# One VectorE wait moved ahead of the statistics, and TensorE's last residual and output products reordered

**Profile.** The page is one execution under the profiler, slowest core; times in us unless marked ns, Lnnn a source line. Parts: engine busy times, 40 slices in busy tenths (PEclk is TensorE's granted clock), DMA queues, the critical chain, the costliest instruction groups (busy, mean ns, idle before and its releaser), DMA issues.

```text
span 302.1 us, 14383 instructions
## 1 busy us (share of the span) xinstructions
PE 292.2 (97%) x5530; PEld 248.4 (82%) x5530; DVE 267.9 (89%) x637; ACT 237.1 (78%) x592; POOL 244.7 (81%) x248
## 2 busy tenths in 40 slices
PE   7989999999999999999999999999999999999985
PEld 6568887988788898889888898989888888887754
DVE  5899899899899999999999999999999797967773
ACT  1567689697879888888989798888989798876643
POOL 3276589799989989899999989899999979873560
PEclk9999999999999999999999999999999999999999
DMA  6971551608145270907254260907252341002024
GB/s 202 305 273 58 169 171 42 209 4 257 64 144 172 61 252 1 310 3 215 98 157 155 75 238 12 300 2 242 71 163 80 95 149 43 28 4 72 5 72 139
DMA packets 28445, 38.61 MB, mean 128 GB/s; under 512 B 2433, under 2 KB 20481, under 8 KB 28418
## 3 DMA queue, kind: packets, MB, share of 16 engines
q1 hardware_dynamic: 28000, 37.94, 38.6%
q10 hardware_dynamic: 418, 0.30, 0.3%
HBM read 29.80 MB, written 8.45 MB: 127 GB/s over the span
## 4 chain that ended last, share of the span: by engine, by line
PE 81%; DVE 6%; POOL 4%; DMA 3%; issue 3%; ACT 2%; POOLq 0%; SPq 0%; DVEq 0%; ACTq 0%
PE bv L1157 28%; PE bk L1157 27%; PE by L1157 13%; PE by L1242 4%; PE bv L1231 4%; PE by L1219 4%; DMA rows<-rows_dram 1%; DVE xstat L818 1%; DMA small<-in_columns_in 1%; POOL xt_raw L450 1%; POOL xt_raw L448 1%; ACT y_s L615 1%; POOL xr L488 1%; DVE ystat L1023 0%; DVE y_s L1014 0%
## 5 line engine op out<-in xcount | busy, mean ns | idle before, releaser
L661 ACT ACTIVATE k_t<-k_t,kmax 128x64 f32<-128x64 f32 x240 | 60.5, 337 | 5.3 <-DVE kmax L953 5.1
L479 POOL TENSOR_TENSOR x_all<-x_all,bo_all 128x1024 f32 (+1 forms) x16 | 40.1, 2507 | 0.2
L448 POOL TENSOR_TENSOR xt_raw<-xt_raw,rows 128x512 f32<-128x512 f32 x28 | 36.3, 1297 | 4.7 <-DMA rows<-rows_dram 4.7
L450 POOL TENSOR_TENSOR xt_raw<-xt_raw,rows 128x512 f32<-128x512 f32 x28 | 36.1, 1290 | 2.2
L439 POOL TENSOR_TENSOR h_lo<-h_s,h_hi 128x512 fp32r<-128x512 f32 x28 | 35.4, 1286 | 0.5 <-ACT h_hi L680 0.4
L289 POOL TENSOR_TENSOR z_s<-z_s,mod_shift 128x512 f32<-128x512 f32 x30 | 30.7, 1044 | 5.8 <-DVE z_s L967 5.6
L615 ACT ACTIVATE y_s<-y_s,yr 128x256 f32<-128x256 f32 x56 | 29.1, 592 | 5.1 <-POOL yr L471 5.1
L1157 PE MATMUL bv<-w_o_hi,h_hi 128*128 128x256 f32 x112 | 29.4, 285 | 0.0
L1157 PE MATMUL bv<-w_o_lo,h_hi 128*128 128x256 f32 x112 | 28.9, 280 | 0.0
L600 ACT ACTIVATE v_s<-bk,small 128x256 f32<-128x256 f32 x32 | 15.2, 474 | 17.4 <-PE bk L1157 16.1
L1157 PEld LDWEIGHTS by<-kv,q_t 32*64 32x64 f32 x2048 | 22.4, 130 | 6.5 <-issue 5.7
(11 more groups left out here) (171 smaller groups left out, 863.4 us busy)
## 6 DMA issues: line engine op xcount, KB each, us to landing
x_all<-in_x SPq DMA_DIRECT2D x15, 512.0 KB, 6.5
out<-x_all SPq DMA_DIRECT2D x15, 512.0 KB, 4.8
xt_raw<-in_x_t SPq DMA_DIRECT2D x14, 512.0 KB, 6.0
rows<-rows_dram SPq DMA_DIRECT2D x14, 512.0 KB, 4.2
off<-in_mask_rows SPq DMA_DIRECT2D x16, 256.0 KB, 6.0
rows_dram<-xr_rows SPq DMA_DIRECT2D x56, 1.0 KB
x_all<-in_x SPq DMA_DIRECT2D x2, 256.0 KB, 3.5
z_s<-in_w_emb SPq DMA_DIRECT2D x1, 512.0 KB, 7.3
```

The source lines that it names most:

```text
L448: nc.gpsimd.tensor_tensor(xc, xc, rows[:, parity, 0, :], ALU.mult).then_inc(xm_d, 1)
L450: nc.gpsimd.tensor_tensor(xc, xc, rows[:, parity, 1, :], ALU.add).then_inc(xs_d, 1)
L479: nc.gpsimd.tensor_tensor(xg, xg, bo_all[:, :].unsqueeze(1).broadcast_to([P, T, D]), ALU.add).then_inc(xb_d, 1)
L661: last = nc.scalar.activation(kk, kk, ACT.Exp, scale=-1.0, bias=kmax[:, c, n:n + 1])
```

**Old kernel.**

| what | before |
|---|---|
| time, median of 3 runs | 303.46 us (302.85 to 303.85) |
| the profiled execution | 303.85 us, span 302.1 us |
| TensorE busy | 292.2 us, 97% |
| VectorE busy | 267.9 us, 89% |
| GpSimd busy | 244.7 us, 81% |
| ScalarE busy | 237.1 us, 78% |
| chain that ended last | PE 81%, DVE 6%, POOL 4%, DMA 3%, issue 3%, ACT 2% |

**Computes.**

```python
xn = _ln(x, ln_w, ln_b)
q = xn @ Wq + bq
k = xn @ Wk + bk + (1.0 - src_mask) * -1000000.0
q = softmax(q.reshape(b, t, h, dh), axis=-1)        # 8 heads of 32
k = softmax(k.reshape(b, t, h, dh), axis=1)         # over the tokens
v = ((xn @ Wv + bv) * src_mask).reshape(b, t, h, dh)
att = einsum('bnhd,bnhl->bhdl', k, v)
y = einsum('bnhd,bhdl->bnhl', q, att).reshape(b, t, d)
scale, shift = split(silu(emb) @ W_emb + b_emb)     # per sequence
hh = _ln(y, ln2_w, ln2_b) * (1.0 + scale) + shift
return x + silu(hh) @ W_out + b_out
```

**Patch.** Three edits. On VectorE the wait for `xr_d` moves from `x_means` to `x_variances`, where it takes the place of the wait for `xmv_d`. On TensorE `late_out` makes the products of a token tile with high and then low parts before those of the next tile, where it made the high ones of both tiles first; the wait for the low parts comes once, after the first four products. In TensorE's tail the residual product of group M, half 0, moves from ahead of the first transposes of group L's y to behind the residuals of tiles 2 and 3.

```diff
@@ x_variances (VectorE)
-                wait(dve, xmv_d, 4 * g)
+                wait(dve, xr_d, 4 * g)
                 for t in tiles:
...
             def x_means(g):
-                wait(dve, xr_d, 4 * g)
                 for t in range(T):
                     wait_apart(dve, xstat_d, 4 * g + t + 1)
                     nc.vector.bn_aggr(xmv[:, t, :], xstat[:, t, :]).then_inc(xmv_d, 1)
@@ late_out (TensorE)
-                pe.wait_ge(hhi_d, 2 * M + 2)
-                for t in (2 * e, 2 * e + 1):
-                    dst = bv_[e][:, (t % 2) * D:(t % 2) * D + D]
-                    for c in range(C):
-                        mm(dst, h_hi_m[:, c, t * P:t * P + P], w_o_hi[:, c, :], False, False)
-                        mm(dst, h_hi_m[:, c, t * P:t * P + P], w_o_lo[:, c, :], False, False)
-                pe.wait_ge(hlo_d, 2 * M + 2)
-                for t in (2 * e, 2 * e + 1):
-                    dst = bv_[e][:, (t % 2) * D:(t % 2) * D + D]
-                    for c in range(C):
-                        last = mm(dst, h_lo_m[:, c, t * P:t * P + P], w_o_hi[:, c, :], False,
-                                  t == 2 * e + 1 and c == C - 1)
-                last.then_inc(o_d, 1)
+                if e == 0:
+                    pe.wait_ge(hhi_d, 2 * M + 2)
+                out_tiles(bv_[e], h_hi_m, h_lo_m, e,
+                          (lambda: pe.wait_ge(hlo_d, 2 * M + 2)) if e == 0 else None, False).then_inc(o_d, 1)
@@ tail (TensorE)
                 x_added(L, 0, bk_)
-                pe.wait_ge(res_d, 2 * (L - 2) + 2)
-                x_added(M, 0, bv_)
                 half_y_transposed(0)
                 pe.wait_ge(zs_d, 2 * M + 2)
                 x_added_tile(2, bk_[1])
                 x_added_tile(3, bt[0])
+                pe.wait_ge(res_d, 2 * (L - 2) + 2)
+                x_added(M, 0, bv_)
                 x_added(M, 1, bv_)
                 half_y_transposed(1)
                 late_out(0)
```

**Effect.** Run time went up by 0.68%.

The changed kernel takes 306.44 us (median of 12 runs, 304.46 to 309.35) against 303.50 us before (302.63 to 304.05 in 12 runs beside it). The ratio is 1.0068 with a 95% interval of 1.0046 to 1.0090, which is about 2.1 us more; it leaves out the two executions that lie over 1.5% above the fastest one (308.13 and 309.35 us). The median is higher than the ratio says because the runs of the changed kernel fall into two kinds. Of 36 recorded executions, 23 show a mean granted clock of TensorE of 0.997 or more and a mean time of 304.84 us; 13 show 0.987 to 0.994 and a mean of 306.98 us. Of the 12 runs behind the median 7 are of the second kind, of the other 24 only 6. The execution that was profiled took 304.73 us and is of the first kind.

What follows compares the result with a forecast made beforehand. TensorE was taken to bound the kernel from about 43 us to the last groups (292.2 us busy of 302.1). The sum 303.46 + 1.15 + 0.47 = 305.08 us gave a forecast of 305.0 us, range 304.1 to 305.7 us.

Steps and rivals of the forecast that it cites:

- the start: VectorE's statistics of group 3 begin later behind the moved wait; delay reaches TensorE's transposes at 43.24 us unabsorbed: +1.15 us.
- the tail: Group M's residual (half 0) leaves TensorE's idle time; second transposes start at 292.12 us instead of 291.65 us: +0.47 us.
- The other 15 groups: Later groups on VectorE: the transpose has already waited for the same semaphore count, so the moved wait is free, gains nothing.
- the strongest rival: One wait less per group shortens VectorE's loop by 0.1 us, slack hides the start: 302.3 us; faster 0.06.
- The order of the late products: Late products on TensorE want low parts after four products, not eight; low part ready 292.84 us, products end 293.0: no stall.

**Why the prediction was right, and where its steps missed.**

The forecast was 305.0 us, slower; measured was a ratio of 1.0068 (1.0046 to 1.0090), near 305.5 us. The main cause is that the change puts some 1.2 us of waiting (0.80 us and 0.40 us in the traces) onto TensorE's path in two places, the start and the tail, and neither is given back. Moving the wait alone gave 1.0065 (1.0040 to 1.0090), moving the residual product alone 1.0037 (1.0011 to 1.0063). The rest of the mean is for the most part a clock effect that the prediction did not have: the executions of the changed kernel at full clock have a mean of 304.84 us, 1.5 us above the 303.38 us of the 12 runs beside them, and the others add 0.8 us to the mean. The 0.3 us between 1.2 and 1.5 us is not resolved: at full clock the kernel before itself had a mean of 303.14 us in one series of runs and 303.74 us in another. That the number came out so close is in part luck: the sum took the start 0.35 us too large, and a clock effect of 0.8 us that it did not hold went the other way.

**The start, said to cost 1.15 us: right in VectorE's wait, too large for TensorE.** VectorE's statistics of group 3 used to run while GpSimd finished group 2's reciprocal deviations. With the wait ahead of them VectorE stood idle for 1.12 us, as forecast. The step that failed was that the whole delay would go through the scale rows' trip through memory to TensorE's transposes at 43 us, with nothing to absorb it. The trip became shorter: from the row transpose to GpSimd's scaling it took 34.48 - 28.09 = 6.39 us, where it had taken 33.26 - 26.44 = 6.82 us, so that the scaling was only 0.79 us late behind a row transpose that was 1.22 us late. This is not the chance of one pair of traces: five with the early wait for group 3 have 5.99 to 6.39 us, four without it 6.69 to 7.31 us. Why the trip is shorter is not shown. And the delay came to TensorE earlier, by a path that the prediction did not have: VectorE's maxima of k were late, ScalarE's exponentials and its copy of q behind them too, and TensorE stood idle for 0.87 us ahead of its y products, which started 0.94 us late at 32.72 us. In the kernel before it had no idle time there, but 0.18 us ahead of the transposes, and that gap took up part of the delay. What stayed on TensorE at the transposes was 0.80 us, not 1.15 us. Counted from VectorE's statistics of group 1, the transposes start after 29.48 us in the mean of the five traces and after 28.68 us in the mean of the four, again 0.80 us apart. In timed runs, moving the wait for group 3 alone gave 1.0024 (0.9998 to 1.0050), 0.7 us by its centre.

**The other 15 groups, said to be free and to bring nothing: right.** In the later groups the row transpose waits for the same count just before. With the wait moved for all groups but group 3 the kernel took 303.82 us against 303.75 us (1.0005, 0.9994 to 1.0017). That also ends the strongest rival, one wait less in each group of a loop in which VectorE is busy 89% of the span: the wait taken off VectorE gave TensorE nothing.

**The tail, said to cost 0.47 us: right, measured 0.40 us.** A residual product of 0.86 us sat in time in which TensorE waited for GpSimd, and was moved behind that time, ahead of transposes that had only 0.4 us to spare. They started 0.47 us later, and 0.40 us of it reached the last copy (14.01 us after VectorE's last reciprocal instead of 13.61 us). With the residual moved alone it was 14.04 us. Issued in both places, early and late, it was still 14.01 us.

**The order of the late products, said to make no new stall: right.** In the changed kernel four products start at 292.95 to 293.39 us and the low parts follow at 293.51 us without a pause. Made alone, the order does bring a pause of 0.27 us, but the kernel kept its time (1.0001, 0.9976 to 1.0026), since another of 0.20 us behind it went away.

**Missing from the sum: the granted clock.** In 13 of 36 executions of the changed kernel the mean clock was 0.987 to 0.994, and these took 306.98 us in the mean against 304.84 us: 2.1 us in 36% of the runs, 0.8 us of the mean time. Of the kernel before, 2 of the 52 executions timed beside the experiments did so. With only the residual moved it was 3 of 12, with only the wait moved (for all groups or for group 3) 3 of 24, with neither (only the other 15 waits, or only the late order) 0 of 24; these counts are too small to say that one of the two places alone does it. With both residuals of the tail moved back, TensorE was idle for 2.36 us, and the trace shows it granted half the clock, 1.2 GHz instead of 2.4 GHz, for about 3.4 us right behind, at a price of 1.7 us. In four traces with a mean clock of 0.998 or 0.999, that of the changed kernel among them, the clock fell to half as well, but only 2.4 to 3.2 us after TensorE's last product had ended, where it costs nothing; in four others it had not fallen by the end of the span, about 3.6 us after that product. So the same stop of TensorE met the fall at different moments. The Trainium skill, page "TensorE: Matmul & The Clock Gate", section "Part 1: The HAM clock gate", names the same two levels, 1.2 and 2.4 GHz, and says that the monitor's window runs freely and is not reset when a kernel starts. The traces agree on the two levels (0.50 and 1.00), and the different moments of the fall would fit the rest, which no run here shows by itself.

What stays open: where in the changed kernel the clock falls. Filling the tail's idle time back to 1.08 us still left 3 of 6 runs at 0.992 to 0.994, so the longer idle time ahead of the first transposes is not needed for it. The start's new idle time of 0.87 us is the other place that the change made, but no trace of a fall there was caught, and the wait moved alone had only 3 such runs in 24, so this is a guess. The shares rest on 4 to 36 runs each. Open too is why moving all waits measured about 1.2 us above moving the one of group 3 while the other 15 alone measured nothing and the two traces are alike; the intervals overlap.

**What to carry to other kernels.**

Before moving a wait ahead of work that used to hide it, look at the one-off steps at the start of a pipeline: a wait that is free in every turn of the loop can be bare in the prologue (here 1.12 us on VectorE and 0.80 us on TensorE), and this loop, bound by TensorE, did not give the time back. Ask for each engine when it first needs what the late one makes, and not only along the longest chain. The residual product cost nothing while TensorE waited for GpSimd; moved behind that wait it cost its 0.86 us less the 0.4 us to spare there. When an edit lengthens an idle time of TensorE, look at the granted clock of many runs and not of one trace, since some of them may pay about 2 us more.

**What was not expected of the hardware.**

- An idle time of TensorE of 2.36 us ahead of the tail's transposes was followed by 3.4 us at half clock in the one trace that caught it, while 1.46 us and 1.74 us in two other traces were not. Behind TensorE's last product the clock fell after 2.4, 2.5, 3.1 and 3.2 us in four traces, and had not fallen about 3.6 us behind it in four others.
- The stretch of the loop without any edit in it varied between 240.77 and 241.61 us from trace to trace, twice the effect of the tail, and the start of the first layer norm's statistics for group 1 moved by up to 0.5 us from run to run.
- A pause of 0.27 us on the engine that bounds the kernel cost nothing, as a second wait of 0.20 us, 3 us behind it, went away.
